# Reciprocal square roots of a transformer block moved from ScalarE and VectorE to one GpSimd power

## The chip, the cores and the metric

The kernel runs on one core of a Trainium2 chip. The metric is the device time of one execution in microseconds (us), taken as the median of several runs.

## The reference

The input `x` is 2 x 1024 tokens of 128 channels. Four residual blocks follow each other, each fed by a layernorm:

```python
x = x + attn_a(layernorm(x))     # local + latent attention, 16 heads of 8
x = x + ffn(layernorm(x))        # the same weights both times
x = x + attn_b(layernorm(x))     # attention over channels, 16 heads of 64
x = x + ffn(layernorm(x))
# layernorm: (x - m) / sqrt(v + 1e-5)
def ffn(x):
    x = x + causal_attention(rmsnorm(x, n1_w))      # 16 heads of 8
    return x + moe(rmsnorm(x, n2_w))                # silu(x up) down, times a gate
# rmsnorm: x * rsqrt(mean(x*x) + 1e-6) * w
def attn_b(x):
    xn = l2norm(x) * dim ** 0.5 * gamma             # l2norm: t / max(sqrt(sum t*t), 1e-12)
    q, k, v = xn @ w_qkv
    q, k = l2norm(q) * exp(temperature), l2norm(k)  # over the tokens
    return softmax(q k^T * 8) v @ w_out
```

Two norms stand in a row in three of the blocks: a layernorm followed at once by an rmsnorm (in `ffn`) or by an l2norm (in `attn_b`). Since the first leaves a mean of zero and a variance of v / (v + 1e-5), both together are one scale for each token.

## The kernel before

The tokens lie in 16 tiles of 128 (8 for each batch element `b`), a token on a partition. Each engine has its instruction stream written out by hand, and semaphores tie them. `X` is the residual stream, `N` the normalised copy, `Z` the layernormed copy that `ffn` adds back, `HT` the transposed copy for TensorE (printed in the trace as `normed_t`).

A norm works on the 8 tiles of one `b` at a time. `moments` on VectorE (lines 993 to 1002) gives mean and variance in `mv`. In `ffn_norm` (L1164) ScalarE takes the root of the variance (`act_root`, L816), VectorE its reciprocal (L1008) and, in two products, the variance after the first norm (L1014, L1015), ScalarE a second root, VectorE a second reciprocal (L1171) and a product (L1172); all are 128 x 8 numbers. `normalise` (L1020) then scales the tiles. GpSimd waits for the first reciprocal and writes `Z` (L1543). This happens for both `b` in both `ffn`, four times. `attn_b` does the same twice (lines 1296 to 1303).

After attention, `ffn` has a norm of its own (called m below): mean squares on VectorE (L1203), a root on ScalarE (L816), a reciprocal on VectorE (L1214), `normalise` (L1023), then transposes on TensorE (L511), the gate (L687) and the up projections (L655), whose banks ScalarE turns through Silu (L868).

Between the norms of `ffn` and m lies the attention core: TensorE makes row maxima (L403, L407, read by VectorE, L1077), scores (L441, L445), which ScalarE exponentiates (L785), and products with the values (L461).

In `attn_b`, VectorE copies the squared norms of q and k, 128 x 520 numbers for each `b`, from PSUM into `nn` (L1312, L1318). ScalarE takes the root (L970), VectorE a maximum with 1e-12 (L1323) and a reciprocal (L1324), and uses them (L1325, L1329). In the trace `nn` has the name of the memory that it shares, `qk_split`. VectorE handles the second `b` only after it is through with the scores of the first.

ScalarE works with function tables: the compiled program holds an `ACT_TABLE_LOAD` wherever Sqrt, Exp and Silu follow each other.

Of the kernel before, what the change touches and what calls it, by code (L numbers as in the profile page):

```python
# [26 lines left out]
P = 128  # L27
# [123 lines left out]
def program(nc, ins, out):  # L151
    x_in = ins["L0_attn_a_x"]
    scratch = nc.dram_tensor("qk_parts", [2, B, H, KBLK, HD, S], BF16, kind="Internal")
    with ExitStack() as ctx:
# [37 lines left out]
        mv = sb("mean_var", [P, TILES, 2])  # L192
        std = sb("std", [P, 2, TILES])
        rstd = sb("rstd", [P, TILES])
        r2 = sb("r2", [P, TILES])
        ms = sb("ms", [P, TILES])
        nscale = sb("nscale", [P, TILES])
        eps = sb("eps", [P, 2])
        tiny = sb("table_out", [P, 1])
# [611 lines left out]

        def act_root(act, s, n, slot, b, src, bias=None, scale=1.0):

            act.wait_ge(s.var, n + 1)
            kw = {} if bias is None else {"bias": bias}
            nc.scalar.activation(std[:, slot, tiles_of(b)], src[:, tiles_of(b)], ACT.Sqrt, scale=scale, **kw).then_inc(s.std, 1)  # L816

        def act_norm_roots(act, s, b, bias, scale):

            act_root(act, s, 2 * b, 0, b, mv[:, :, 1], eps[:, 0:1])  # L820
            act_root(act, s, 2 * b + 1, 1, b, ms, bias, scale)

        def act_copy(act, which, dst):
# [22 lines left out]
        def act_ffn(act, n):  # L846
            s, f_ = sf[n], f"f{n}"
            for b in range(B):
                act_norm_roots(act, s, b, eps[:, 1:2], 1.0)
# [9 lines left out]
            act_root(act, sm[n], 0, 0, 0, ms, eps[:, 1:2])  # L859
            act_copy(act, chunks_of(0), ht)  # L860
            act_root(act, sm[n], 1, 0, 1, ms, eps[:, 1:2])
# [12 lines left out]
            nc.scalar.activation(SR[:, :, :], SR[:, :, :], ACT.Exp).then_inc(s_gx[n], 1)  # L874
            hidden(2)
            hidden(3)

        @block.scalar
        def _(act):
# [31 lines left out]
            for b in range(B):  # L911
                act_root(act, sa, b, 0, b, mv[:, :, 1], eps[:, 0:1])
            act.wait_ge(s_wa, N_A * 16)
# [45 lines left out]

            act_norm_roots(act, sbb, 0, None, float(D))  # L960
            for b in range(B):
                act_copy(act, chunks_of(b), ht)
                bank = toA.take(act)
                nc.scalar.copy(gram[:, b, :], bank[:, 0:D]).then_inc(s_aempty, 1)
                if b == 0:
                    act_norm_roots(act, sbb, 1, None, float(D))
                act_copy(act, range(4), lambda c: TB[b][:, c * CH:(c + 1) * CH])
            for b in range(B):
                act.wait_ge(s_dempty, toD.at["b nk"][2 * b + 1])
                nc.scalar.activation(nn[:, b, :], nn[:, b, :], ACT.Sqrt).then_inc(s_b.root, 1)  # L970
            for b in range(B):
# [11 lines left out]
        def _(dve):  # L983
# [8 lines left out]

            def moments(src, s, n, b):
# [10 lines left out]
                dve.wait_ge(s.var, n + 1)  # L1004

            def layernorm_root(s, n, b):
                dve.wait_ge(s.std, n + 1)
                v.reciprocal(rstd[:, tiles_of(b)], std[:, 0, tiles_of(b)]).then_inc(s.rstd, 1)  # L1008
                dve.wait_ge(s.rstd, b + 1)

            def mean_square(s, b):

                m, r = ms[:, tiles_of(b)], rstd[:, tiles_of(b)]
                link(v.tensor_tensor(m, mv[:, tiles_of(b), 1], r, ALU.mult))  # L1014
                v.tensor_tensor(m, m, r, ALU.mult).then_inc(s.var, 1)  # L1015

# [147 lines left out]
            def ffn_norm(n, b):  # L1164

                s, at = sf[n], tiles_of(b)
                moments(X, s, 2 * b, b)
                layernorm_root(s, 2 * b, b)
                mean_square(s, b)
                dve.wait_ge(s.std, 2 * b + 2)  # L1170
                link(v.reciprocal(r2[:, at], std[:, 1, at]))  # L1171
                link(v.tensor_tensor(nscale[:, at], rstd[:, at], r2[:, at], ALU.mult))  # L1172
                normalise(X, nscale, s, b)
# [10 lines left out]
            def ffn(n):  # L1184
# [14 lines left out]
                def mean_squares(b):  # L1199
                    at = tiles_of(b)  # L1200
                    moments(Z, None, 0, b)
                    link(v.tensor_tensor(ms[:, at], mv[:, at, 0], mv[:, at, 0], ALU.mult))
                    v.tensor_tensor(ms[:, at], ms[:, at], mv[:, at, 1], ALU.add).then_inc(m.var, 1)  # L1203

# [3 lines left out]
                for b in range(B):  # L1208
# [4 lines left out]
                    dve.wait_ge(m.std, b + 1)  # L1213
                    link(v.reciprocal(r2[:, at], std[:, 0, at]))  # L1214
                    normalise(Z, r2, m, b, False)
# [37 lines left out]
            for b in range(B):  # L1253
                moments(X, sa, b, b)
            for b in range(B):
                layernorm_root(sa, b, b)
                normalise(X, rstd, sa, b)
# [35 lines left out]
            for b in range(B):  # L1293
                at = tiles_of(b)
                expert(0, b)
                moments(X, sbb, 2 * b, b)
                layernorm_root(sbb, 2 * b, b)
                mean_square(sbb, b)
                dve.wait_ge(sbb.std, 2 * b + 2)
                link(v.tensor_scalar(r2[:, at], std[:, 1, at], 1e-12, None, ALU.max))  # L1300
                link(v.reciprocal(r2[:, at], r2[:, at]))
                link(v.scalar_tensor_tensor(out=nscale[:, at], in0=rstd[:, at], scalar=float(D) ** 0.5, in1=r2[:, at],
                                            op0=ALU.mult, op1=ALU.mult))
                normalise(X, nscale, sbb, b)
# [5 lines left out]
            for b in range(B):  # L1310
                bank = toD.take(dve)
                v.tensor_scalar(nn[:, b, 0:PAIRS], bank[:, 0:PAIRS], 0.0, None, ALU.max).then_inc(s_dempty, 1)  # L1312
                for i in range(2):
                    bank = toD.take(dve)
                    for h2 in range(2):
# [3 lines left out]
                                               bank[rows, :].rearrange("p (a w e) -> p a w e", w=2, e=BD)[:, :, h2, :],  # L1319
                                               0.0, None, ALU.max)  # L1320
# [130 lines left out]
        def _(pool):  # L1451
# [8 lines left out]
            nc.gpsimd.memset(eps[:, 0:1], 1e-5)  # L1460
            nc.gpsimd.memset(eps[:, 1:2], 1e-6)
            nc.gpsimd.affine_select(out=idf[:, :], in_=idf[:, :], compare_op=ALU.not_equal, fill=1.0, base=0,
# [68 lines left out]
            for b in range(B):  # L1531
# [46 lines left out]
```

## Time and profile before

| | |
|---|---|
| median of 3 runs | 1080.92 us (1078.14 to 1083.13) |
| span of the profiled execution, first to last instruction | 1082.3 us |
| TensorE / VectorE / ScalarE / GpSimd busy | 87% / 63% / 48% / 9% |
| mean granted TensorE clock | 0.921 of full speed |
| `ACT_TABLE_LOAD` instructions in the compiled program | 16 |

The profiled execution has no time of its own beside its span. The span is 1.4 us above the median and inside the range of the three runs, so that sums made on the span carry over to the median to about that much. Busy shares are averages over stages with different limits; what a change is worth is read where it stands.

### The profile page before, as it was taken

To read this page: it belongs to the slowest core of one execution; us is meant where nothing else is said; L and a number is where in the kernel's file an instruction comes from. 1 tells how busy PE (TensorE), PEld (TensorE's weight loads), DVE (VectorE), ACT (ScalarE), POOL (GpSimd) and SP (SyncE) were. 2 spreads that over 40 slices of the span, in tenths; PEclk is the share of its full clock that TensorE was granted. 3 is DMA by queue.
4 is the path that set the end of the run, shared out by engine and by line. 5 is a ranking of instruction groups with operands and counts; after the bars stand their busy time and mean duration, and the time that the engine had idled before them with its cause. 6 is when DMAs were issued, how large, how long until landed. Compare 5 with 4: busy or idle time off the path is not lost.

```text
span 1082.3 us, 20154 instructions
## 1 busy us (share of the span) xinstructions
PE 937.4 (87%) x7261; PEld 524.3 (48%) x7261; DVE 687.1 (63%) x1269; ACT 524.2 (48%) x1017; POOL 98.9 (9%) x115
## 2 busy tenths in 40 slices
PE   1898999998458899999999899467899999999988
PEld 0486666665433344443444577343343444443467
DVE  7974644545876876667764346767776866667152
ACT  1431445454131466665666544132356666666752
POOL 9600000001430000000000000022000000000010
PEclk9867999999675999999999989686799999999999
DMA  5320422110041301110010000006221111110001
GB/s 166 108 59 1 123 60 76 44 46 2 0 132 34 101 24 45 45 45 22 22 45 2 1 1 1 1 9 158 64 60 31 33 29 45 44 44 1 2 1 39
DMA packets 49685, 47.80 MB, mean 44 GB/s; under 512 B 8744, under 2 KB 43216, under 8 KB 49488
## 3 DMA queue, kind: packets, MB, share of 16 engines
q1 hardware_dynamic: 47744, 46.30, 15.6%
q8 instruction: 47, 0.77, 0.3%
q10 hardware_dynamic: 1872, 0.55, 0.3%
q14 instruction: 22, 0.18, 0.1%
HBM read 32.80 MB, written 13.63 MB: 43 GB/s over the span
## 4 chain that ended last, share of the span: by engine, by line
PE 69%; DVE 20%; ACT 5%; issue 4%; DMA 1%; POOL 1%; SPq 0%; DVEq 0%; ACTq 0%
PE pv_bank L461 17%; PE score_bank L441 13%; PE max_bank L403 12%; DVE neg_max L1077 10%; PE score_bank L445 5%; PE max_bank L407 4%; PE max_bank L655 2%; ACT probs L785 2%; PE score_bank L663 2%; PE max_bank L511 2%; DVE normed L1020 1%; PE score_bank L519 1%; DVE stats L996 1%; PE max_bank L534 1%; DVE qk_rest L1042 1%
## 5 line engine op out<-in xcount | busy, mean ns | idle before, releaser
L785 ACT ACTIVATE probs<-score_bank 128x512 f32<-128x512 f32 (+2 forms) x784 | 393.8, 554 | 310.9 <-PE score_bank L445 218.0
L1077 DVE TENSOR_REDUCE neg_max<-max_bank 128x4 f32<-128x1024 f32 (+7 forms) x416 | 417.8, 1046 | 167.5 <-PE max_bank L407 166.9
L403 PE MATMUL max_bank<-k_rows,q_rows 96*128 96x256 bf16 (+3 forms) x1024 | 263.9, 327 | 38.8 <-DVE neg_max L1077 29.6
L441 PE MATMUL score_bank<-q_rows,k_rows 98*128 98x512 bf16 (+3 forms) x1056 | 281.2, 313 | 8.1 <-ACT probs L785 6.3
L461 PE MATMUL pv_bank<-probs,v_group 128*32 128x512 f32 (+3 forms) x2112 | 206.7, 463 | 0.3
L441 PEld LDWEIGHTS score_bank<-q_rows,k_rows 98*128 98x128 bf16 x1056 | 99.5, 99 | 171.9 <-ACT probs L785 85.7
L403 PEld LDWEIGHTS max_bank<-k_rows,q_rows 96*128 96x128 bf16 x1024 | 92.3, 101 | 129.5 <-DVE neg_max L1077 74.5
L407 PE MATMUL max_bank<-causal_n,ident_b 128*128 128x128 bf16 x512 | 109.7, 228 | 0.0
L445 PE MATMUL score_bank<-causal_t,ident_b 128*128 128x128 bf16 x512 | 101.2, 223 | 0.0
L1441 POOL COPY v_group<-v_all 128x288 f32 (+1 forms) x24 | 11.7, 494 | 635.3 <-PE pv_bank L461 623.8
L407 PEld LDWEIGHTS max_bank<-causal_n,ident_b 128*128 128x128 bf16 x512 | 52.0, 102 | 34.5 <-issue 6.8
L461 PEld LDWEIGHTS pv_bank<-probs,v_group 128*32 128x32 f32 x2112 | 41.8, 108 | 51.3 <-issue 23.3
L445 PE MATMUL score_bank<-local_t,ident_b 128*128 128x256 bf16 (+1 forms) x288 | 62.7, 259 | 0.0
L511 PE MATMUL max_bank<-ident_f,normed 128*128 128x128 f32 x96 | 20.8, 353 | 47.9 <-DVE normed L1020 45.5
L407 PE MATMUL max_bank<-local_n,ident_b 128*128 128x256 bf16 (+1 forms) x256 | 59.7, 275 | 0.0
L445 PEld LDWEIGHTS score_bank<-causal_t,ident_b 128*128 128x128 bf16 x512 | 50.9, 99 | 1.8
L1071 DVE COPY neg_max_rows<-max_bank 32x128 bf16<-32x128 bf16 x48 | 10.1, 210 | 54.6 <-PE max_bank L418 54.1
L827 ACT COPY normed_t<-max_bank 128x512 f32<-128x512 f32 x36 | 20.3, 587 | 48.2 <-PE max_bank L511 48.2
L511 PEld LDWEIGHTS max_bank<-ident_f,normed 128*128 128x128 f32 x96 | 13.7, 159 | 55.3 <-issue 42.2
L1543 POOL TENSOR_SCALAR z<-x,mean_var,rstd 128x128 f32<-128x128 f32 x32 | 25.7, 814 | 120.8 <-DVE rstd L1008 120.8
L655 PE MATMUL max_bank<-normed_t,f_up_t 128*128 128x512 f32 x64 | 30.8, 629 | 0.5 <-ACT probs L868 0.5
L445 PEld LDWEIGHTS score_bank<-local_t,ident_b 128*128 128x128 bf16 x288 | 28.6, 99 | 2.6
(260 smaller groups left out, 893.2 us busy)
## 6 DMA issues: line engine op xcount, KB each, us to landing
q_rows<-qk_parts SPq DMA_DIRECT2D x144, 96.0 KB
k_rows<-qk_parts SPq DMA_DIRECT2D x144, 96.0 KB
qk_parts<-qk_split SPq DMA_DIRECT2D x48, 256.0 KB, 3.6
b_qkv_w<-L_attn_b_w_qkv SPq DMA_DIRECT2D x1, 1536.0 KB, 10.3
x<-L_attn_a_x SPq DMA_DIRECT2D x2, 512.0 KB, 5.6
out<-x SPq DMA_DIRECT2D x4, 256.0 KB, 2.3
q_rows<-neg_max_rows SPq DMA_DIRECT2D x48, 8.0 KB
b_out_w<-L_attn_b_w_out SPq DMA_DIRECT2D x1, 512.0 KB, 11.3
```

The costliest lines, as they stand in the source:

```text
L403: mm = nc.tensor.matmul(bank[:, at + k:at + k + w], QA[par][0:MROW, qb // HQ, j, qb % HQ * P:(qb % HQ + 1) * P], KA[par][0:MROW, j, k0 + k ...
L407: mm = nc.tensor.matmul(bank[:, at + nk - m:at + nk], idb[:, :], mask_n[:, mask_n.shape[1] - m:], start=False, stop=True, skip_group_check ...
L441: mm = nc.tensor.matmul(bank[:, at:at + nq], KA[par][:, j, kb * P:(kb + 1) * P], QA[par][:, c, j, q0 - c * CH:q0 - c * CH + nq], start=u = ...
L445: mm = nc.tensor.matmul(bank[:, at:at + mask[1]], idb[:, :], mask_t[:, mask[0]:mask[0] + mask[1]], start=False, stop=True, skip_group_chec ...
L461: mm = nc.tensor.matmul(pv[j * VW:(j + 1) * VW, at:at + nq], VST[par][:, j, kb, :], PR[:, half + j, 0:nq], start=new, stop=last, skip_grou ...
L511: tr = nc.tensor.transpose(bank[:, t * P:(t + 1) * P], src[:, c * TPC + t, :], idf[:, :])
L655: nc.tensor.matmul(bank, f_up[:, f * P:(f + 1) * P], HT[:, c * CH:(c + 1) * CH], start=True, stop=True).then_inc(s_afull, 1)
L663: mm = nc.tensor.matmul(bank[:, t * P:(t + 1) * P], PR[:, c % 2 * G + f, t * P:(t + 1) * P], f_dn[:, f, :], start=f == 0, stop=f == FB - 1)
L785: nc.scalar.activation(PR[:, half + heads[0]:half + heads[0] + nh, 0:nq], st[n % ST_RING][:, 0:nh * nq].rearrange("p (h q) -> p h q", h=nh ...
L827: nc.scalar.copy(dst(c), bank).then_inc(s_aempty, 1)
L1077: v.tensor_reduce(nmax[:, heads[0]:heads[0] + nh, qb], src[:, :, 0:nk], AX.X, ALU.max, negate=True).then_inc(s.mfree, 1)
L1543: last = nc.gpsimd.tensor_scalar(Z[:, t, :], X[:, t, :], mv[:, t, 0:1], rstd[:, t:t + 1], ALU.subtract, ALU.mult)
```

## The change

GpSimd gets an operation `inverse_root`, which is a two-operand `pow` with a constant -0.5.

- In the four norms of `ffn`, VectorE forms `v * (1 + 1e-6) + 1e-11` in one instruction, GpSimd raises it to -0.5, and VectorE normalises. GpSimd also computes the plain layernorm scale for `Z` itself, by one addition and a second `pow`.
- In the two norms of `attn_b` it is a maximum on VectorE and one `pow`.
- In the four norms m, GpSimd takes the `pow` of the mean square. Its addition to `X` (L1550 before), which used to come ahead of that point, now stands behind it.
- The norms of q and k in `attn_b` are a `pow` of 128 x 520 for each `b`; the maximum with 1e-24 is folded into the copy from PSUM.
- The first layernorm of the program keeps Sqrt and reciprocal.

```diff
@@ ScalarE: act_root and act_norm_roots go, with all that calls them @@
-            nc.scalar.activation(std[:, slot, tiles_of(b)], src[:, tiles_of(b)], ACT.Sqrt, scale=scale, **kw).then_inc(s.std, 1)
...
-            for b in range(B):
-                act.wait_ge(s_dempty, toD.at["b nk"][2 * b + 1])
-                nc.scalar.activation(nn[:, b, :], nn[:, b, :], ACT.Sqrt).then_inc(s_b.root, 1)
@@ VectorE, ffn_norm @@
-                moments(X, s, 2 * b, b)
-                layernorm_root(s, 2 * b, b)
-                mean_square(s, b)
-                dve.wait_ge(s.std, 2 * b + 2)
-                link(v.reciprocal(r2[:, at], std[:, 1, at]))
-                link(v.tensor_tensor(nscale[:, at], rstd[:, at], r2[:, at], ALU.mult))
+                moments(X, s, b)
+                v.tensor_scalar(ms[:, at], mv[:, at, 1], 1.0 + 1e-6, 1e-11, ALU.mult, ALU.add).then_inc(s.std, 1)
+                dve.wait_ge(s.rstd, b + 1)
                 normalise(X, nscale, s, b)
@@ VectorE, m @@
                     dve.wait_ge(m.std, b + 1)
-                    link(v.reciprocal(r2[:, at], std[:, 0, at]))
                     normalise(Z, r2, m, b, False)
@@ VectorE, attn_b @@
                 dve.wait_ge(s_b.root, b + 1)
-                link(v.tensor_scalar(nn[:, b, :], nn[:, b, :], 1e-12, None, ALU.max))
-                link(v.reciprocal(nn[:, b, :], nn[:, b, :]))
@@ GpSimd @@
+            def inverse_root(dst, src):
+                return nc.gpsimd.tensor_tensor(dst, src, neg_half[:, :].broadcast_to([P, dst.shape[1]]), ALU.pow)
+
             for n in range(2):
                 for b in range(B):
-                    pool.wait_ge(sf[n].rstd, b + 1)
+                    pool.wait_ge(sf[n].std, b + 1)
+                    inverse_root(nscale[:, tiles_of(b)], ms[:, tiles_of(b)]).then_inc(sf[n].rstd, 1)
+                    link(nc.gpsimd.tensor_scalar(plain[:, tiles_of(b)], mv[:, tiles_of(b), 1], 1e-5, None, ALU.add))
+                    link(inverse_root(rstd[:, tiles_of(b)], plain[:, tiles_of(b)]))
...
+                    pool.wait_ge(sm[n].var, b + 1)
+                    inverse_root(r2[:, tiles_of(b)], ms[:, tiles_of(b)]).then_inc(sm[n].std, 1)
                     pool.wait_ge(ring.empty, ring.at[f"f{n} proj"][-1])
...
+                if n == 0:
+                    for b in range(B):
+                        pool.wait_ge(sbb.std, b + 1)
+                        inverse_root(nscale[:, tiles_of(b)], ms[:, tiles_of(b)]).then_inc(sbb.rstd, 1)
+                    for b in range(B):
+                        pool.wait_ge(s_dempty, toD.at["b nk"][2 * b + 1])
+                        inverse_root(nn[:, b, :], nn[:, b, :]).then_inc(s_b.root, 1)
```

The order of instructions shows three places. First VectorE at the first norm of the first `ffn`, before the change (`stats` and `mean_var` are the moments, `normed` is `N`):

```order
L996 BN_STATS stats<-x 128x6 x8
L999 BN_AGGR mean_var<-stats 128x2 x8
L1008 RECIPROCAL rstd<-std 128x8
L1014 TENSOR_TENSOR ms<-mean_var,rstd 128x8
L1015 TENSOR_TENSOR ms<-ms,rstd 128x8
L1171 RECIPROCAL r<-std 128x8
L1172 TENSOR_TENSOR nscale<-rstd,r 128x8
L1020 TENSOR_SCALAR normed<-x,mean_var,nscale 128x128 x8
```

And the same place of the changed kernel:

```order
L979 BN_STATS stats<-x 128x6 x8
L982 BN_AGGR mean_var<-stats 128x2 x8
L1140 TENSOR_SCALAR ms<-mean_var 128x8
L992 TENSOR_SCALAR normed<-x,mean_var,nscale 128x128 x8
```

Five small instructions between the moments and the scaling have become one, and the wait for ScalarE twice has become a wait for GpSimd once.

Second, ScalarE at norm m of the first `ffn`, before the change, from the end of the attention core to the first Silu (L868):

```order
L791 COPY pv_t<-pv_bank 128x512
L827 COPY normed_t<-max_bank 128x512 x2
L816 ACT_TABLE_LOAD
L816 ACTIVATE std<-ms,eps 128x8
L827 COPY normed_t<-max_bank 128x512 x2
L816 ACTIVATE std<-ms,eps 128x8
L868 ACT_TABLE_LOAD
L868 ACTIVATE probs<-max_bank 128x512 x8
```

And in the changed kernel:

```order
L793 COPY pv_t<-pv_bank 128x512
L818 COPY normed_t<-max_bank 128x512 x4
L856 ACT_TABLE_LOAD
L856 ACTIVATE probs<-max_bank 128x512 x8
```

The four copies now follow each other, and one of the two table loads is gone. Over the whole program 16 table loads have become 9: five at L816 and the two ahead of the first exponential of each `ffn` core (L785) are gone.

Third, GpSimd behind the core of the first `ffn`, in the changed kernel (`r` is the scale of m, `qk_split` is `nn`):

```order
L1503 TENSOR_TENSOR r<-ms,neg_half 128x8
L1521 TENSOR_TENSOR x<-x,z 128x1024
L1503 TENSOR_TENSOR r<-ms,neg_half 128x8
L1521 TENSOR_TENSOR x<-x,z 128x1024
L1503 TENSOR_TENSOR nscale<-ms,neg_half 128x8 x2
L1503 TENSOR_TENSOR qk_split<-qk_split,neg_half 128x520 x2
```

Before the change only the two additions to `x` stood there. The two large powers take the place of a root on ScalarE and, for each `b`, a maximum and a reciprocal on VectorE.

## Rows read from the trace of the kernel before

**Rows 1.** The page, part 1: busy time of each engine.
```profile
PE 937.4 (87%) x7261; PEld 524.3 (48%) x7261; DVE 687.1 (63%) x1269; ACT 524.2 (48%) x1017; POOL 98.9 (9%) x115
```
**Rows 2.** The page, part 4: the chain that ended last, by engine.
```profile
PE 69%; DVE 20%; ACT 5%; issue 4%; DMA 1%; POOL 1%; SPq 0%; DVEq 0%; ACTq 0%
```
**Rows 3.** Timeline, first `ffn` norm: start, duration (us), engine, line, operation, count, [idle before].
```profile
291.93 0.64 DVE L999 BATCH_NORM_AGGREGATE mean_var<-stats 128x2 f32<-128x6 f32 x8
292.60 0.30 ACT L816 ACTIVATE std<-mean_var,eps 128x8 f32<-128x8 f32 x1 [0.40 <-DVE mean_var L999]
293.00 0.20 DVE L1008 RECIPROCAL rstd<-std 128x8 f32<-128x8 f32 x1 [0.43 <-ACT std L816]
...
293.32 6.42 POOL L1543 TENSOR_SCALAR z<-x,mean_var,rstd 128x128 f32<-128x128 f32 x8 [11.67 <-DVE rstd L1008]
...
293.64 0.30 ACT L816 ACTIVATE std<-ms,eps 128x8 f32<-128x8 f32 x1 [0.74 <-DVE ms L1015]
...
294.43 2.29 DVE L1020 TENSOR_SCALAR normed<-x,mean_var,nscale 128x128 f32<-128x128 f32 x8
294.92 2.33 PE L511 MATMUL max_bank<-ident_f,normed 128*128 128x128 f32 x8 [2.40 <-DVE normed L1020]
```
**Rows 4.** Groups by line and form, ScalarE: busy us, mean ns, idle before.
```profile
L816 ACT ACT_TABLE_LOAD x5 | 6.4, 1283 | 0.1
L785 ACT ACT_TABLE_LOAD x2 | 2.6, 1283 | 30.0 <-PE score_bank L445 30.0
```
**Rows 5.** Timeline, first exponential of the first `ffn` core.
```profile
336.33 1.28 ACT L785 ACT_TABLE_LOAD   x1 [15.92 <-PE score_bank L445]
...
338.28 0.61 PE L441 MATMUL score_bank<-q_rows,k_rows 98*128 98x512 bf16 x1 [0.97 <-ACT probs L785]
```
**Rows 6.** Timeline, norm m of the first `ffn`, first `b`.
```profile
611.85 0.17 DVE L1203 TENSOR_TENSOR ms<-ms,mean_var 128x8 f32<-128x8 f32 x1
...
616.80 0.29 DVE L1109 TENSOR_TENSOR attn_out<-pv_bank,rsum 128x128 f32<-128x128 f32 x1
...
617.71 2.00 PE L564 MATMUL score_bank<-f_o_t,normed_t 128*128 128x128 f32 x16
...
618.51 1.28 ACT L816 ACT_TABLE_LOAD   x1
...
620.21 0.20 DVE L1214 RECIPROCAL r<-std 128x8 f32<-128x8 f32 x1 [3.11 <-ACT std L816]
620.44 1.66 DVE L1023 TENSOR_SCALAR normed<-z,r 128x128 f32<-128x128 f32 x8
620.88 1.61 PE L511 MATMUL max_bank<-ident_f,normed 128*128 128x128 f32 x8 [1.17 <-DVE normed L1023]
```
**Rows 7.** Timeline, TensorE in the second `ffn`, up projections.
```profile
1048.69 3.70 PE L655 MATMUL max_bank<-normed_t,f_up_t 128*128 128x512 f32 x8 [0.49 <-ACT probs L868]
```
**Rows 8.** Timeline, TensorE at the second `b` norm of `attn_b`.
```profile
665.57 1.44 PE L511 MATMUL max_bank<-ident_f,normed 128*128 128x128 f32 x8
```
**Rows 9.** Timeline, norms of q and k, first `b`.
```profile
676.67 0.86 DVE L1318 TENSOR_SCALAR qk_split<-score_bank 64x256 f32<-64x256 f32 x2
...
677.57 0.64 ACT L970 ACTIVATE qk_split<-qk_split 128x520 f32<-128x520 f32 x1 [4.09 <-DVE qk_split L1318]
...
678.70 3.40 DVE L1324 RECIPROCAL qk_split<-qk_split 128x520 f32<-128x520 f32 x1
...
682.14 0.17 DVE L1325 SCALAR_TENSOR_TENSOR b_qscale<-qk_split,b_temperature 128x8 f32<-128x8 f32 x1
```
**Rows 10.** Groups by line and form: two-operand instructions on GpSimd and VectorE.
```profile
L1550 POOL TENSOR_TENSOR x<-x,z 128x1024 f32<-128x1024 f32 x4 | 9.4, 2356 | 139.9 <-DVE z L1196 139.9
L1537 POOL TENSOR_TENSOR x<-x,a_out_b 128x2048 f32<-128x2048 f32 x1 | 4.5, 4488 | 0.0
...
L1332 DVE TENSOR_TENSOR qk_split<-qk_split,b_qscale 128x512 f32<-128x512 f32 x2 | 1.4, 691 | 0.1
...
L1014 DVE TENSOR_TENSOR ms<-mean_var,rstd 128x8 f32<-128x8 f32 x6 | 1.0, 167 | 0.2
```

More of the change, by code:

```diff
@@ L192, in program @@
         mv = sb("mean_var", [P, TILES, 2])
-        std = sb("std", [P, 2, TILES])
+        std = sb("std", [P, TILES])
         rstd = sb("rstd", [P, TILES])
+        plain = sb("plain_variance", [P, TILES])
         r2 = sb("r2", [P, TILES])
@@ L197, in program @@
         nscale = sb("nscale", [P, TILES])
-        eps = sb("eps", [P, 2])
+        eps = sb("eps", [P, 1])
+        neg_half = sb("neg_half", [P, 1])
         tiny = sb("table_out", [P, 1])
@@ L810, in act_core @@
             body(GROUPS // 2 - 1, True)
-        def act_root(act, s, n, slot, b, src, bias=None, scale=1.0):
-            act.wait_ge(s.var, n + 1)
-            kw = {} if bias is None else {"bias": bias}
-            nc.scalar.activation(std[:, slot, tiles_of(b)], src[:, tiles_of(b)], ACT.Sqrt, scale=scale, **kw).then_inc(s.std, 1)
-        def act_norm_roots(act, s, b, bias, scale):
-            act_root(act, s, 2 * b, 0, b, mv[:, :, 1], eps[:, 0:1])
-            act_root(act, s, 2 * b + 1, 1, b, ms, bias, scale)
         def act_copy(act, which, dst):
@@ L848, in act_ffn @@
             for b in range(B):
-                act_norm_roots(act, s, b, eps[:, 1:2], 1.0)
                 act_copy(act, chunks_of(b), ht)
@@ L858, in act_ffn @@
             act_copy(act, chunks_of(1), ht)
-            act_root(act, sm[n], 0, 0, 0, ms, eps[:, 1:2])
             act_copy(act, chunks_of(0), ht)
-            act_root(act, sm[n], 1, 0, 1, ms, eps[:, 1:2])
             def hidden(c):
@@ L911, in _ @@
             for b in range(B):
-                act_root(act, sa, b, 0, b, mv[:, :, 1], eps[:, 0:1])
+                act.wait_ge(sa.var, b + 1)
+                nc.scalar.activation(std[:, tiles_of(b)], mv[:, tiles_of(b), 1], ACT.Sqrt, bias=eps[:, 0:1]).then_inc(sa.std, 1)
             act.wait_ge(s_wa, N_A * 16)
@@ L958, in _ @@
             act_ffn(act, 0)
-            act_norm_roots(act, sbb, 0, None, float(D))
             for b in range(B):
@@ L964, in _ @@
                 nc.scalar.copy(gram[:, b, :], bank[:, 0:D]).then_inc(s_aempty, 1)
-                if b == 0:
-                    act_norm_roots(act, sbb, 1, None, float(D))
                 act_copy(act, range(4), lambda c: TB[b][:, c * CH:(c + 1) * CH])
-            for b in range(B):
-                act.wait_ge(s_dempty, toD.at["b nk"][2 * b + 1])
-                nc.scalar.activation(nn[:, b, :], nn[:, b, :], ACT.Sqrt).then_inc(s_b.root, 1)
             for b in range(B):
@@ L991, in link, with moments @@
                 dve.wait_ge(s_dstep, step.n)
-            def moments(src, s, n, b):
+            def moments(src, s, b):
                 for t in range(TPB * b, TPB * (b + 1)):
@@ L1003, in moments @@
                 last.then_inc(s.var, 1)
[L1004 to L1015, printed above, removed]
+                dve.wait_ge(s.var, b + 1)
             def normalise(src, scale, s, b, centre=True):
@@ L1200, in mean_squares @@
                     at = tiles_of(b)
-                    moments(Z, None, 0, b)
+                    moments(Z, None, b)
                     link(v.tensor_tensor(ms[:, at], mv[:, at, 0], mv[:, at, 0], ALU.mult))
-                    v.tensor_tensor(ms[:, at], ms[:, at], mv[:, at, 1], ALU.add).then_inc(m.var, 1)
+                    v.scalar_tensor_tensor(out=ms[:, at], in0=ms[:, at], scalar=1e-6, in1=mv[:, at, 1],
+                                           op0=ALU.add, op1=ALU.add).then_inc(m.var, 1)
                 attention(0)
@@ L1253, in _ @@
             for b in range(B):
-                moments(X, sa, b, b)
+                moments(X, sa, b)
             for b in range(B):
-                layernorm_root(sa, b, b)
+                dve.wait_ge(sa.std, b + 1)
+                link(v.reciprocal(rstd[:, tiles_of(b)], std[:, tiles_of(b)]))
                 normalise(X, rstd, sa, b)
@@ L1295, in _ @@
                 expert(0, b)
[L1296 to L1303, printed above, removed]
+                moments(X, sbb, b)
+                v.tensor_scalar(ms[:, at], mv[:, at, 1], 1e-29 / D, None, ALU.max).then_inc(sbb.std, 1)
+                dve.wait_ge(sbb.rstd, b + 1)
                 normalise(X, nscale, sbb, b)
@@ L1311, in _ @@
                 bank = toD.take(dve)
-                v.tensor_scalar(nn[:, b, 0:PAIRS], bank[:, 0:PAIRS], 0.0, None, ALU.max).then_inc(s_dempty, 1)
+                v.tensor_scalar(nn[:, b, 0:PAIRS], bank[:, 0:PAIRS], 1e-24, None, ALU.max).then_inc(s_dempty, 1)
                 for i in range(2):
@@ L1319, in _ @@
                                                bank[rows, :].rearrange("p (a w e) -> p a w e", w=2, e=BD)[:, :, h2, :],
-                                               0.0, None, ALU.max)
+                                               1e-24, None, ALU.max)
                     last.then_inc(s_dempty, 1)
                 dve.wait_ge(s_b.root, b + 1)
-                link(v.tensor_scalar(nn[:, b, :], nn[:, b, :], 1e-12, None, ALU.max))
-                link(v.reciprocal(nn[:, b, :], nn[:, b, :]))
                 link(v.scalar_tensor_tensor(out=cq[:, b, :], in0=nn[:, b, 0:PAIRS], scalar=8.0, in1=b_tmp[:, :],
@@ L1460, in _ @@
             nc.gpsimd.memset(eps[:, 0:1], 1e-5)
-            nc.gpsimd.memset(eps[:, 1:2], 1e-6)
+            nc.gpsimd.memset(neg_half[:, :], -0.5)
             nc.gpsimd.affine_select(out=idf[:, :], in_=idf[:, :], compare_op=ALU.not_equal, fill=1.0, base=0,
```

## The prediction

> **What bounds the kernel now.** I read the page first. TensorE is busy for 87% of the span, VectorE and ScalarE for far less, and GpSimd for 9% [rows 1]. The chain of work that ended last says the same in another way: 69% of it is TensorE, 20% VectorE, 5% ScalarE and 1% GpSimd [rows 2]. Most of that chain is attention cores, which this change leaves alone. So the change matters only in the short stretches between the cores, where the engines wait for each other, and there I read the timeline, instruction by instruction, with one question: what does the next engine on the chain start on, and how long after its input was final? The reader is to see that a norm is a ladder of tiny instructions, 0.17 to 0.30 us each, with a hand-over of some 0.1 us at each change of engine.
>
> **The four norms ahead of the cores.** In the first, the moments end at 292.57 and the scaling starts at 294.43, which is 1.86 us of ladder; TensorE stands idle for 2.40 us until the first scaled tile [rows 3]. The other three have the same length within 0.02 us. After the change this stretch holds one small VectorE instruction (0.17, as the other small ones), a hand-over to GpSimd (0.12: the reciprocal ends at 293.20 and GpSimd starts at 293.32), one power of 128 x 8, which I call T8, and a hand-over back (0.10, as from ScalarE: 292.90 to 293.00) [rows 3]. With 0.03 of gap behind the moments that is 0.42 + T8, so each place returns 1.44 - T8. All four lie on the chain, since TensorE waits for the scaling and everything up to the core waits for TensorE. GpSimd's work on `Z` starts later by an addition and a second power, which is covered: it takes 6.42 us [rows 3] and is needed only after the core, and GpSimd then waits 4 to 5 us for values before it can stage them. If the two small operations ever took more than those 4 us, the first products with the values would be late.
>
> **The table loads.** A load takes 1.28 us. Seven of 16 vanish, five at L816 and two at L785 [rows 4]. The two at L785 stand at the head of a core. There ScalarE loads the table only when the first score is ready, at 336.33, and TensorE then idles 0.97 us because the score banks are not freed [rows 5]. Without the Sqrt before them these loads go, and each core starts 0.97 us earlier: 1.94 in all. Of the five at L816, the ones ahead of the norms of `ffn` and `attn_b` are hidden, because ScalarE is idle or TensorE is busy with the down projections; I cost them at nothing. The two in m are not hidden.
>
> The Trainium skill ("ScalarE: Activation LUTs", What ACT_TABLE_LOAD costs) puts every switch at 1283 ns plus a drain of about 1380 ns. The trace agrees on the load alone (1283 ns). If a drain came with it, the four loads on the path would return up to 1.38 us more each, an estimate from that page of 5.5 us in all.
>
> **Norm m, first `b`.** The mean square is final at 612.02, but ScalarE reaches the root only behind two copies and the load at 618.51, so VectorE, free at 617.09, waits 3.11 us; TensorE is through with its projection at 619.71 and then idles 1.17 us before the transposes [rows 6]. After the change GpSimd takes the power at once: it has 5 us until VectorE is free, so T8 costs nothing here, and what ends the wait is TensorE itself. That returns 1.17, and 0.3 more because the transposes no longer follow the scaling tile by tile (four of them take 0.8 at the pace of the scaling, 1.66 for eight, and 0.5 at the pace of the projection, 2.00 for 16) [rows 6]. In the second `ffn` the first Silu also comes late, since its table load stands behind the second root, and TensorE idles 0.49 [rows 7]. Sum: 1.5 + 1.5 + 0.5 = 3.5. At the second `b` the up projections lie over the norm, and I cost it at nothing. GpSimd's addition to `X` of 2.36 us [rows 10] moves behind the power; `X` is read 20 us later.
>
> **The two norms of `attn_b`.** The first ends while TensorE is at the down projections: nothing. At the second, TensorE goes into the transposes with no idle time at all [rows 8]; their length of 1.44 shows that they are paced a little by the scaling. I take 0.2.
>
> **The norms of q and k.** This is the one place where the change adds work. Before, the last copy ends at 677.53 and VectorE goes on at 682.14: 4.61 us for root, maximum and reciprocal of 128 x 520 [rows 9]. The second `b` takes the same 4.61. After: 0.12 + T520 + 0.10, where T520 is the power of 128 x 520. VectorE stands behind that wait with the scores of this `b`, and behind them with the copies of the next `b`, on which the second power waits. So the two powers can't overlap, each lies whole on the chain, and TensorE and ScalarE wait for VectorE.
>
> **What a power costs.** No power is in the trace, so I bound it. GpSimd's two-operand instruction takes 2356 ns for 1024 numbers and 4488 for 2048, so 0.23 us and 2.08 ns for each number in a partition [rows 10]. No power can beat that: T520 = 1.31, T8 = 0.24. From the other side, VectorE has one costly function to compare: its reciprocal takes 3.40 us for 520 [rows 9] and 0.20 for 8 [rows 3], 6.25 ns a number, and its two-operand instruction 691 ns for 512 and 167 for 8, 1.04 ns [rows 10]. A reciprocal is thus six plain passes. A power is a logarithm, a product and an exponential. I take 6 + 1 + 6 = 13 plain passes, 27.0 ns a number, as an estimate: T520 = 14.3, T8 = 0.45. It is nearer to the reciprocal than to the plain pass because it can't be one arithmetic step; the rows give no upper end, and I let 68 ns (33 passes) be the end of the range.
>
> **The sum.** With t for the ns of one number:
> four norms -4 x (1.44 - T8); core heads -1.94; m -3.5; `attn_b` -0.2; q and k 2 x (0.22 + T520 - 4.61).
> This is -18.8 + 1.072 t us. At t = 27.0: -4.0 - 1.9 - 3.5 - 0.2 + 19.8 = +10.2 us. On the span of 1082.3 that is 1092.5; on the median of 1080.9 it is 1091. The two differ by less than the runs do among each other. Break-even is t = 17.5 ns, a T520 of 9.3 us.
>
> **The rivals.**
> *Faster, the power is nearly a plain pass.* For it: GpSimd's arithmetic is a program, and a well filled loop may hide much of it behind its 2.08 ns a number; every one of the small ladders shortens whatever t is. Against it: VectorE needs six passes for less. At t = 2.08 the sum is -16.6 and the time 1064. It decides below t = 12.5 ns (T520 of 6.7 us), where the gain passes 5.4 us.
> The Trainium skill ("GPSIMD Engine Reference", Engine selection) has elementwise work on VectorE, with GpSimd about two times slower for two operands. On a plain pass the rows agree (2.08 against 1.04 ns), and if the rule covered the power too, it would be this rival, near 1064.
> *No change that can be measured.* Half a per cent, 5.4 us, is about what this kernel's runs can tell. One costly function instead of two, t of 12.5 to 22.6 ns, lands between 1075.5 and 1086.3: the ladders pay for the powers.
> *Much slower.* Numbers treated in small lots, with special cases looked at one by one, t above 68 ns: above 1135. Nothing in the rows speaks for it, and nothing excludes it.
> *The loads are worth more than their 1.28 us*, with the drain: 1085.5. Against it: the load at 618.51 is followed by the root with nothing between (VectorE's wait ends at 620.21, which is load, root and hand-over) [rows 6]. 3 in 100.
>
> **Chances.** Forecast, slower by over 0.5% through the two large powers: 0.47, of it 0.10 above 1135. Within 0.5%: 0.20. Faster by over 0.5%: 0.33, of it 0.07 below 1066. The range of 1066 to 1135 leaves out 0.17; the forecast's own range is 1086 to 1135.
>
> **What would show it.** In the changed kernel's profile: seven table loads gone; the stretch from the moments to the scaling 0.9 us instead of 1.86 at the four norms; VectorE's 3.11 us wait in m gone and TensorE's transposes straight behind its projection; no idle TensorE of 0.97 at the head of a core. Against that, two GpSimd instructions of some 14 us in `attn_b`, with VectorE idle for as long in front of L1288, and nearly all of the added time in that one stretch. The prediction is wrong if these two take under 9 us. It is also wrong if a power of 128 x 8 has a large fixed cost: above 1.44 us the four norms lose instead of gaining, and above 5 us m does too.

## The result and the profile after

The changed kernel takes 1227.86 us (1227.55 to 1232.63), the kernel before 1080.48 us in the same comparison: a ratio of 1.136 (95% interval 1.1319 to 1.14), so 147 us slower. I had forecast 1091 us in a range of 1066 to 1135. The direction was right, the size was not, by a factor of more than ten.

The page of the changed kernel, parts 1 and 4, answers to [rows 1, 2]:

```profile
PE 931.0 (76%) x7261; PEld 521.6 (42%) x7261; DVE 679.4 (55%) x1235; ACT 509.9 (41%) x992; POOL 290.8 (24%) x135
...
PE 60%; DVE 17%; POOL 15%; issue 4%; ACT 3%; DMA 1%; SPq 0%; ACTq 0%; DVEq 0%
```

GpSimd was 1% of the chain and is now 15% of a longer one. Every other engine's busy time has become a little less, in microseconds too, so as a sum no other engine's work became slower. The groups by line and form on GpSimd give the price of every power:

```profile
L1503 POOL TENSOR_TENSOR qk_split<-qk_split,neg_half 128x520 f32<-128x520 f32 x2 | 166.7, 83365 | 18.1 <-DVE qk_split L1283 18.1
...
L1503 POOL TENSOR_TENSOR nscale<-ms,neg_half 128x8 f32<-128x8 f32 x6 | 9.9, 1647 | 75.5 <-DVE ms L1140 46.4 <-DVE ms L1267 29.0
...
L1503 POOL TENSOR_TENSOR rstd<-plain_variance,neg_half 128x8 f32<-128x8 f32 x4 | 6.7, 1672 | 0.3
L1503 POOL TENSOR_TENSOR r<-ms,neg_half 128x8 f32<-128x8 f32 x4 | 6.6, 1649 | 136.5 <-DVE ms L1172 136.5
```

The two large powers take 83.37 us each. The small ones take 1.65. A line through both is 0.37 us plus 159.6 ns for each number of a partition, 77 times GpSimd's plain pass of 2.08 ns [rows 10].

The timeline shows the first large one, with what waits behind it; it answers to [rows 9]:

```profile
672.72 83.37 POOL L1503 TENSOR_TENSOR qk_split<-qk_split,neg_half 128x520 f32<-128x520 f32 x1 [13.16 <-DVE qk_split L1283]
756.12 0.17 DVE L1288 SCALAR_TENSOR_TENSOR b_qscale<-qk_split,b_temperature 128x8 f32<-128x8 f32 x1 [83.48 <-POOL qk_split L1503]
...
757.07 1.97 PE L719 MATMUL score_bank<-b_qkv_w,pv_t 128*64 128x64 f32 x32 [80.82 <-DVE qk_split L1292]
...
761.00 83.36 POOL L1503 TENSOR_TENSOR qk_split<-qk_split,neg_half 128x520 f32<-128x520 f32 x1 [4.91 <-DVE qk_split L1283]
```

VectorE stands for 83.48 us, then handles the scores of this `b` and copies the next, and the second power starts 4.9 us after the first has ended. The two powers do not overlap.

Setting the two timelines beside each other at points that both have, the 148.6 us between the spans (1082.3 and 1230.9) fall so:

| stretch | before, ends at | after, ends at | difference of the stretch |
|---|---|---|---|
| start to the first `ffn` moments | 292.57 | 293.55 | +1.0 (no changed work in it) |
| to the first mean square of m | 612.02 | 612.02 | -1.0 |
| to the last q and k copy, first `b` | 677.53 | 672.60 | -4.9 |
| to the use of the norms, second `b` | 691.54 | 844.39 | +157.8 |
| to the second mean square of m | 1032.35 | 1184.92 | -0.3 |
| to the end | 1082.3 | 1230.9 | -4.0 |

So one stretch cost 157.8 us, and the rest was some 9 shorter. Not all of these 9 are the change's doing: the experiment on norm m below takes them apart.

The small ladder, which answers to [rows 3], on VectorE and GpSimd:

```profile
292.91 0.64 DVE L982 BATCH_NORM_AGGREGATE mean_var<-stats 128x2 f32<-128x6 f32 x8
293.58 0.17 DVE L1140 TENSOR_SCALAR ms<-mean_var 128x8 f32<-128x8 f32 x1
293.83 1.66 POOL L1503 TENSOR_TENSOR nscale<-ms,neg_half 128x8 f32<-128x8 f32 x1 [11.20 <-DVE ms L1140]
...
295.53 2.14 DVE L992 TENSOR_SCALAR normed<-x,mean_var,nscale 128x128 f32<-128x128 f32 x8 [1.78 <-POOL nscale L1503]
```

From 293.55 to 295.53 are 1.98 us, where it was 1.86. Two roots on ScalarE and five small instructions on VectorE, 1.52 us of work together, have been replaced by one small instruction and one power, and the power alone takes 1.66. And norm m, which answers to [rows 6]:

```profile
612.10 1.66 POOL L1503 TENSOR_TENSOR r<-ms,neg_half 128x8 f32<-128x8 f32 x1 [61.05 <-DVE ms L1172]
...
617.14 1.66 DVE L995 TENSOR_SCALAR normed<-z,r 128x128 f32<-128x128 f32 x8
...
617.72 2.00 PE L566 MATMUL score_bank<-f_o_t,normed_t 128*128 128x128 f32 x16
...
619.55 1.04 PE L513 MATMUL max_bank<-ident_f,normed 128*128 128x128 f32 x8
```

Here the power ends at 613.76, 3.4 us before VectorE could use it. VectorE no longer waits, and the transposes start straight behind the projection. This is where a slow but free engine pays.

### The profile page after: what moved, and what is told of

The parts are those of the page before. It is cut to its first block, busy times and chain, and to the rows that moved or that the text cites. A ratio compares the mean times of both kernels' runs of the same rounds, so it can differ in the third digit from the quotient of the medians.

```text
span 1230.9 us, 20109 instructions
## 1 busy us (share of the span) xinstructions
PE 931.0 (76%) x7261; PEld 521.6 (42%) x7261; DVE 679.4 (55%) x1235; ACT 509.9 (41%) x992; POOL 290.8 (24%) x135
## 4 chain that ended last, share of the span: by engine, by line
PE 60%; DVE 17%; POOL 15%; issue 4%; ACT 3%; DMA 1%; SPq 0%; ACTq 0%; DVEq 0%
PE pv_bank L463 15%; POOL qk_split L1503 14%; PE score_bank L443 11%; PE max_bank L405 11%; DVE neg_max L1049 9%; PE score_bank L447 4%; PE max_bank L409 4%; PE max_bank L657 2%; ACT probs L787 2%; PE score_bank L665 2%; DVE normed L992 1%; PE max_bank L513 1%; DVE qk_split L1019 1%; PE max_bank L536 1%; DVE qk_rest L1014 1%
## 5 line engine op out<-in xcount | busy, mean ns | idle before, releaser
L1503 POOL TENSOR_TENSOR qk_split<-qk_split,neg_half 128x520 f32<-128x520 f32 x2 | 166.7, 83365 | 18.1 <-DVE qk_split L1283 18.1
L956 ACT ACTIVATE qk_split<-qk_split 128x512 f32<-128x512 f32 x2 | 1.3, 630 | 177.0 <-DVE qk_split L1297 177.0
L729 PE MATMUL max_bank<-b_out_w,qk_split 64*64 64x128 f32 x64 | 5.7, 346 | 90.0 <-DVE qk_split L1303 90.0
L719 PE MATMUL score_bank<-b_qkv_w,pv_t 128*64 128x64 f32 x64 | 3.1, 271 | 80.8 <-DVE qk_split L1292 80.8
```

Source lines behind the costliest of these rows:

```text
L1503: return nc.gpsimd.tensor_tensor(dst, src, neg_half[:, :].broadcast_to([P, dst.shape[1]]), ALU.pow)
```

## The experiments

Two theories stood after the result. A: the two large powers are the whole loss, their price goes by the number of elements, and everything else in the change is a small gain. Against it: the small powers or what they do to GpSimd's queue cost too; or the wide power is dear for its values, its repeated exponent or its many partitions.

**The norms of q and k put back.** The changed kernel, with this edit (and the wait for GpSimd's root kept as a wait for ScalarE's):

```diff
-                        inverse_root(nn[:, b, :], nn[:, b, :]).then_inc(s_b.root, 1)
+                nc.scalar.activation(nn[:, b, :], nn[:, b, :], ACT.Sqrt).then_inc(s_b.root, 1)
...
                 dve.wait_ge(s_b.root, b + 1)
+                link(v.reciprocal(nn[:, b, :], nn[:, b, :]))
```

> The changed kernel with the norms of q and k back on ScalarE and VectorE (root, then reciprocal; the clamp stays folded into the copy), all small powers kept. Theory A (the two large powers lie whole on the chain, 157.8 us between them, and all the rest of the change is a gain): 1227.9 - 157.8 = 1070, plus 1.3 for a Sqrt table load that now stands on the chain ahead of the first root and minus 0.9 for the two clamps that stay folded, so about 1070.5 and a ratio to before of 0.991. Rival B (the small powers of 1.65 us, above the 1.44 at which the four norms break even, eat what the table loads return): no change, 1078 to 1083. Rival C (part of the added time is something else, such as TensorE's clock after the long idle stretches): above 1083.

Measured: 1069.38 us (1064.91 to 1072.75), ratio 0.9895 (0.9858 to 0.9932). That is theory A, and rivals B and C are out: without the two large powers the change is a gain of 1%. One term of the expectation was wrong on the way. The Sqrt table load does not stand on the chain, because ScalarE takes it before it waits for VectorE:

```profile
660.48 1.28 ACT L956 ACT_TABLE_LOAD   x1
664.55 0.64 ACT L956 ACTIVATE qk_split<-qk_split 128x520 f32<-128x520 f32 x1 [2.78 <-DVE qk_split L1286]
```

**Only the large powers.** The kernel before, with the norms of q and k moved the other way:

```diff
-                nc.scalar.activation(nn[:, b, :], nn[:, b, :], ACT.Sqrt).then_inc(s_b.root, 1)
-                link(v.tensor_scalar(nn[:, b, :], nn[:, b, :], 1e-12, None, ALU.max))
-                link(v.reciprocal(nn[:, b, :], nn[:, b, :]))
+                        nc.gpsimd.tensor_tensor(nn[:, b, :], nn[:, b, :], neg_half[:, :].broadcast_to([P, NW]),
+                                                ALU.pow).then_inc(s_b.root, 1)
```

The maximum is folded into the copy here too.

> The kernel before with nothing changed but the norms of q and k, which become the two large powers. Theory A: 1080.5 + 157.8 = 1238, since both powers lie whole on the chain. Rival C (a part of the 157.8 comes from the small powers or from their effect on GpSimd's queue): clearly under 1238.

Measured: 1236.97 us (1235.0 to 1243.06), ratio 1.1456 (1.1398 to 1.1515), 156 us above before. Alone they cost more than the whole change did, and the difference of about 9 us is what the rest returns, by two medians that each vary by several us.

**Half the width.** The changed kernel, with the power over the first 260 of the 520 numbers alone; ScalarE and VectorE take the others meanwhile:

```diff
-                        inverse_root(nn[:, b, :], nn[:, b, :]).then_inc(s_b.root, 1)
+                        inverse_root(nn[:, b, 0:HALF], nn[:, b, 0:HALF]).then_inc(s_b.root, 1)
+                nc.scalar.activation(nn[:, b, HALF:], nn[:, b, HALF:], ACT.Sqrt).then_inc(s_rt, 1)
+                link(v.reciprocal(nn[:, b, HALF:], nn[:, b, HALF:]))
```

> The changed kernel with the power over the first 260 of the 520 numbers; the other 260 take root and reciprocal on ScalarE and VectorE meanwhile. Theory A with a cost by the number, 0.37 us + 159.6 ns for each number of a partition (the line through the two measured durations 1.65 us at 8 and 83.37 us at 520): a power of 41.9 us, and a time of 1227.9 - 2 x 41.5 = 1145. Rival D (the wide power is dear for its values or its fixed part, so that halving the width does not halve it): a power far from 42 us and a time far from 1145.

Measured: 1148.58 us (1142.96 to 1148.99), ratio 1.0624 (1.0574 to 1.0673). Groups by form, GpSimd:

```profile
L1510 POOL TENSOR_TENSOR qk_split<-qk_split,neg_half 128x260 f32<-128x260 f32 x2 | 83.6, 41812 | 18.1 <-DVE qk_split L1288 18.1
```

The power takes 41.8 us, where the line gave 41.9. Halving the width halves it, and the time follows: the expected 1145 lies inside the range of the runs, 3.6 us under their median.

**What the price depends on.** The first experiment's kernel, with nine powers of several shapes behind the last work (the expectation counts eleven; the edit has nine):

```diff
+            for p, m in ((128, 32), (128, 64), (128, 128), (16, 128), (8, 128), (64, 128)):
+                power(p, m, neg_half[0:p, :].broadcast_to([p, m]))
+            power(128, 96, ex[:, 0:96])
+            link(nc.gpsimd.memset(ex, 1.0))
+            power(128, 72, ex[:, 0:72])
+            link(nc.gpsimd.tensor_tensor(ot[:, 0:88], ex[:, 0:88], ex[:, 0:88], ALU.pow))
```

> The first experiment's kernel with eleven more powers on GpSimd behind its last work, on scratch data (a square plus 0.001), to read their durations. Theory A, by the number and nothing else: width 32, 64 and 128 on 128 partitions take 5.5, 10.6 and 20.8 us; width 128 on 16, 8 and 64 partitions takes 20.8 too, as all partitions go in step; a stored exponent in place of the repeated one (width 96) takes 15.7; exponent 1.0 (width 72) takes 11.9; base and exponent 1.0 (width 88) take 14.4. Rival D (the values count): the last two much shorter. Rival E (partitions of a group go one after the other): 8 partitions take half of 16. Rival F (the repeated exponent is what is slow): width 96 much under 15.7.

The kernel took 1185.49 us in its one run, which says nothing here. The groups by form, with busy time and mean ns, are what it was for:

```profile
L1539 POOL TENSOR_TENSOR z<-z,neg_half 128x128 f32<-128x128 f32 x1 | 20.7, 20726 | 0.1
L1539 POOL TENSOR_TENSOR z<-z,neg_half 64x128 f32<-64x128 f32 x1 | 20.7, 20709 | 0.1
L1539 POOL TENSOR_TENSOR z<-z,neg_half 8x128 f32<-8x128 f32 x1 | 20.7, 20707 | 0.1
L1539 POOL TENSOR_TENSOR z<-z,neg_half 16x128 f32<-16x128 f32 x1 | 20.7, 20705 | 0.1
L1539 POOL TENSOR_TENSOR z<-z 128x96 f32<-128x96 f32 x1 | 15.7, 15656 | 0.1
L1539 POOL TENSOR_TENSOR z<-z,neg_half 128x64 f32<-128x64 f32 x1 | 10.5, 10520 | 0.1
L1539 POOL TENSOR_TENSOR z<-z,neg_half 128x32 f32<-128x32 f32 x1 | 5.4, 5443 | 0.1
```

and from the timeline of the same kernel the two with a plain exponent:

```profile
1157.02 11.87 POOL L1539 TENSOR_TENSOR z<-z 128x72 f32<-128x72 f32 x1
1168.96 14.36 POOL L1546 TENSOR_TENSOR z<-z 128x88 f32<-128x88 f32 x1
```

All of them lie on the line within 1%. The number of partitions changes nothing from 8 to 128, so rival E is out; a stored exponent costs what a repeated one does, so F is out; an exponent of 1.0 (width 72) and a base of 1.0 (width 88) are not treated specially, so D is out. The price is 160 ns for each number of a partition and nothing else that I varied.

**Norm m alone.** The kernel before, with only the m roots as GpSimd powers (VectorE adds the 1e-6 in the instruction that it had there, and GpSimd's addition to `X` stands behind the power):

```diff
-            act_root(act, sm[n], 0, 0, 0, ms, eps[:, 1:2])
-            act_root(act, sm[n], 1, 0, 1, ms, eps[:, 1:2])
-                    link(v.reciprocal(r2[:, at], std[:, 0, at]))
+                    pool.wait_ge(sm[n].var, b + 1)
+                    nc.gpsimd.tensor_tensor(r2[:, tiles_of(b)], ms[:, tiles_of(b)],
+                                            neg_half[:, :].broadcast_to([P, TPB]), ALU.pow).then_inc(sm[n].std, 1)
```

> The kernel before with nothing changed but the four norms m, which become powers of 128 x 8 on GpSimd (1.65 us each). Theory A: the wait of 3.11 us at the first b goes, and the whole gain seen between the mean square of m and the end of each ffn in the changed kernel comes from here, 4.9 us in the first and 4.0 us in the second, so 1080.7 - 8.9 = 1072 and a ratio of 0.992. Rival B: only what TensorE waited there (1.17 + 0.3 in each, 0.5 in the second) is returned, as the prediction had it, 1077.2 and 0.997; the rest of the 8.9 us came from elsewhere in the change.

Measured: 1075.42 us (1070.54 to 1085.23), ratio 0.9928 (0.99 to 0.9955), between the two theories: a gain of 5.4 us and not of 8.9. The reason shows when the stretch from the mean square of m to the first down projection is taken from every profile. Where TensorE has its full granted clock throughout, it is 23.01 us with the old m (three places in two kernels) and 20.69 to 20.72 with a new one, so 2.32 us a place. Some executions have a stretch at the lower clock in it, and then it is longer in either kind: 23.95 to 25.58 with the old m, some 22.4 with the new. The windows show it for the same 15 us of the kernel before and of the one after (the columns are busy time of PE, PEld, DVE, ACT and POOL, then the granted clock, the busy share of the DMA engines and GB/s):

```profile
620.00:635.00 15.00, 14.12 (x45) 8.74 (x46) 7.74 (x40) 7.38 (x13) 2.35 (x1) 0.77 0.00 1
```

```profile
620.00:635.00 15.00, 14.47 (x82) 10.12 (x81) 9.03 (x49) 9.51 (x15) 3.97 (x2) 1.00 0.00 1
```

The clock of the first is a mean of full speed and the lower of TensorE's two levels. The kernel with only the large powers, which has the old m, kept 1.00 in this place and took 23.01 us, so the old m does not need a dip. Whether it makes one more likely is open: the dip is in three of the six places with the old m and in three of the twelve with a power in m. What is left behind the second m, from the first down projection to the end, has the same work in both kernels and differs in the same way:

```profile
1055.36:1082.30 26.94, 23.04 (x146) 19.02 (x145) 8.08 (x43) 6.04 (x10) 0.00 (x0) 0.94 0.13 40
```

```profile
1205.61:1230.90 25.29, 21.41 (x146) 17.39 (x145) 8.07 (x43) 6.05 (x10) 0.00 (x0) 0.97 0.15 42
```

So of the 4.9 and 4.0 us of the ledger above, 2.3 each are norm m; 2.6 in the first and 1.7 in the second come from the longer time at the lower clock in that one execution of the kernel before.

**The Exp table loaded early.** The kernel before, with one instruction added:

```diff
                 act_norm_roots(act, s, b, eps[:, 1:2], 1.0)
+                if b == 1:
+                    nc.scalar.activation(tiny[:, :], eps[:, 0:1], ACT.Exp)
```

> The kernel before with one ScalarE exponential of a single column added behind the last root ahead of each ffn core, so that the Exp table is loaded while ScalarE waits anyway; no GpSimd power. Theory A: the load at the head of each core leaves the chain, 0.97 us each by TensorE's wait and at most 1.28, so 1080.7 - 1.9 to 2.6 = 1078.5, ratio 0.998. Rival: the core heads are bound by something else (the row maxima on VectorE), and nothing changes.

Measured: 1078.49 us (1074.55 to 1080.18), ratio 0.9973 (0.9953 to 0.9992): 2.3 us faster, inside the expected 1.9 to 2.6. The loads at the head of the cores were on the chain. In the second `ffn`, from the scaling of the second `b` to the first exponential are 24.53 us, where the kernel before takes 25.81 at nearly the same mean clock (0.64 and 0.63): 1.28 less, which is the load. It now runs where ScalarE waits anyway:

```profile
730.09 1.28 ACT L851 ACT_TABLE_LOAD   x1
731.38 0.20 ACT L851 ACTIVATE table_out<-eps 128x1 f32<-128x1 f32 x1
```

No GpSimd is needed to remove the loads from the chain. Taken alone, m returns 5.4 us and the two loads 2.3, and the four norms lose some 0.5: 7.2 us. The rest of the change returned 9.1 by the second experiment and 11.3 by the first, where 0.9 of it are the folded maxima. The interval of the first, 7.3 to 15.3 us, is wide enough for this difference, and no run shows it to be more than that.

**The root ahead of the copies.** The kernel before, with one line moved, so that ScalarE takes the root of m while it waits for TensorE:

```diff
+            act_root(act, sm[n], 0, 0, 0, ms, eps[:, 1:2])
             act_copy(act, chunks_of(1), ht)
-            act_root(act, sm[n], 0, 0, 0, ms, eps[:, 1:2])
```

> The kernel before with one line moved: at m, first b, ScalarE takes the root ahead of the two copies instead of behind them. No power on GpSimd. Theory G (the gain at m is one of order on ScalarE, whichever engine computes the root): the first part of the gain comes back, VectorE's wait of 3.11 us is gone and TensorE keeps its clock in the first ffn, 1080.7 minus 6 to 8.9 = 1073 or so. Rival H (it takes a free engine: the table load and the root delay the copies that follow them): TensorE waits for the copies instead, and the gain is under 3 us.

Measured: 1075.83 us (1070.4 to 1085.21), ratio 0.9954 (0.9925 to 0.9983). The 4.98 us under before are between the two expectations, but the trace settles the mechanism:

```profile
606.83 1.28 ACT L816 ACT_TABLE_LOAD   x1
608.12 0.30 ACT L816 ACTIVATE std<-ms,eps 128x8 f32<-128x8 f32 x1
...
611.18 0.59 ACT L827 COPY normed_t<-max_bank 128x512 f32<-128x512 f32 x1 [2.75 <-PE max_bank L511]
...
611.97 1.66 DVE L1023 TENSOR_SCALAR normed<-z,r 128x128 f32<-128x128 f32 x8
```

The root runs while ScalarE would be idle, the copies still wait for TensorE (2.75 us) and not the other way round, and VectorE's wait is gone. The stretch to the down projections is 20.69 us in both `ffn`, the same as with GpSimd. Theory G holds: what the change gained at m is a matter of order. Its 6 to 8.9 us had the dip of the clock in them; at full clock the two places are worth 4.6.

**One root for both norms.** To the first experiment's kernel, in place of the powers ahead of the cores (and likewise in `attn_b`, with the early Exp load):

```diff
-                v.tensor_scalar(ms[:, at], mv[:, at, 1], 1.0 + 1e-6, 1e-11, ALU.mult, ALU.add).then_inc(s.std, 1)
-                dve.wait_ge(s.rstd, b + 1)
+                nc.scalar.activation(std[:, tiles_of(b)], mv[:, tiles_of(b), 1], ACT.Sqrt, bias=eps[:, 1:2],
+                                     scale=1.0 + 1e-6).then_inc(s.std, 1)
+                dve.wait_ge(s.std, b + 1)
+                link(v.reciprocal(nscale[:, at], std[:, at]))
```

> The first experiment's kernel (norms of q and k on ScalarE and VectorE, m on GpSimd) with the two norms in a row ahead of the cores and in attn_b taken as one root on ScalarE and one reciprocal on VectorE, in place of a GpSimd power, and the Exp table loaded early ahead of each core. By the ladder, 0.03 + 0.30 + 0.10 + 0.20 + 0.03 = 0.66 us from the moments to the scaling in place of 1.98 at the four norms (5.3 us) and 0.9 in place of 2.1 at the last norm of attn_b (1.2), and no Sqrt table load ahead of the first q and k root (1.3): theory A gives 1069.4 - 7.8 = 1061.6, ratio 0.982. Rival: these stretches are covered by something else, and it stays at 1069.

Measured: 1066.17 us (1060.15 to 1074.75), ratio 0.9857 (0.981 to 0.9903), the best of all. It beats the kernel before clearly. Against the first experiment's kernel the intervals overlap (3.2 us between the medians), so the expected 7.8 us are not shown as a sum, and 1.3 of them were the table load that was never on the chain. The ladder is shown:

```profile
293.63 0.30 ACT L841 ACTIVATE std<-mean_var,eps 128x8 f32<-128x8 f32 x1
294.02 1.67 POOL L1521 TENSOR_TENSOR rstd<-plain_variance,neg_half 128x8 f32<-128x8 f32 x1
294.03 0.20 DVE L1156 RECIPROCAL nscale<-std 128x8 f32<-128x8 f32 x1 [0.44 <-ACT std L841]
294.27 2.14 DVE L1007 TENSOR_SCALAR normed<-x,mean_var,nscale 128x128 f32<-128x128 f32 x8
```

From the end of the moments at 293.59 to the scaling are 0.68 us, in place of 1.86 before and 1.98 in the changed kernel. That this shortens the chain shows where the clock is equal: in the second `ffn`, from the first moments to the mean square of m, here and in the first experiment's kernel:

```profile
702.76:1018.00 315.24, 286.60 (x2184) 129.80 (x2184) 210.88 (x321) 179.19 (x358) 22.08 (x28) 0.94 0.17 45
```

```profile
697.91:1015.49 317.58, 286.72 (x2184) 129.63 (x2184) 210.67 (x320) 177.12 (x354) 24.55 (x30) 0.94 0.16 44
```

Two ladders that are 1.3 us shorter each take 2.34 us off. In the first `ffn`, where this kernel had the lower mean clock (0.95 and 0.96), it is only 0.35. The one power left here, for `Z`, runs beside the scaling, where nobody waits for it.

## Why the prediction was wrong

- **What bounds the stretches** was right. The norms of q and k are one serial chain for each `b`, and each large power lay on it whole. With the measured T520 of 83.37 the prediction's own term 2 x (0.22 + T520 - 4.61) gives 157.96; the ledger has 157.78.
- **The price of a power is the step that failed.** The prediction took 13 plain passes, 27.0 ns a number, as a logarithm, a product and an exponential, the first and the last at the weight of VectorE's reciprocal, and let 68 ns end the range. It is 159.6 ns, 77 passes. The rows bounded it only from below; the central value was carried over from another function on another engine, and the upper end of 68 ns had no row behind it. The rival that happened, much slower, had a chance of 0.10. With the measured prices put in, the sum is +0.8 - 1.9 - 3.5 - 0.2 + 158.0 = +153 us, against 147 measured and 148.6 between the two profiles. Of the 4.6 us to the latter, 3.7 are at m (7.2 between these profiles, with the dip of the clock) and 0.4 at the four norms.
- **The four norms.** The break-even of 1.44 us for T8 was put rightly, and T8 came out at 1.65 in place of 0.45: the places lose 0.10 to 0.14 us each, where a gain of 1.0 each was forecast. The hand-overs were a little shorter than taken (0.08 to GpSimd for 0.12, 0.04 back for 0.10).
- **The core heads** were right: 1.9 forecast, 2.3 measured alone (0.9 to 5.1 by the interval).
- **Norm m** was right in its mechanism, and also in that T8 is covered there. Its size was taken at 3.5 and is 2 x 2.32 = 4.6 at full clock: TensorE's wait of 0.49 for the first Silu, seen only in the second `ffn`, is in both when the clock is full (the kernel with only the large powers has it in the first), and the transposes got 0.57 us shorter (1.61 to 1.04), where 0.3 was taken.
- **What was expected in the changed profile** came partly: seven loads gone, m without its wait, nearly all added time in one stretch. The 0.9 us at the norms and the two instructions of 14 us did not.
- **The Trainium skill** ("ScalarE: Activation LUTs", What ACT_TABLE_LOAD costs) puts a drain of about 1380 ns beside each load of 1283 ns. The rows agree on the load. In the kernel with the root moved ahead, the load runs from 606.83 to 608.11 and the root starts at 608.12; and taking the load out of the head of the second core shortened it by 1.28 us, where load and drain together would be 2.66 by an estimate from that page, if all of it lay on the chain. No run here shows the drain.
- **The Trainium skill's choice of engine** ("GPSIMD Engine Reference", Engine selection) puts elementwise work on VectorE, with GpSimd about two times slower for two operands. That agrees with the rows for a plain pass (2.08 against 1.04 ns). Carried over to the power it was the rival near 1064 us, and that did not happen: the power takes 77 plain passes.

## What to carry to other kernels

An operation that no row shows has no upper bound from rows of another engine. When a change puts 520 of them in each partition on the chain, measure one first, and price it by its width. Here a power is affordable only at a width of 8 and where there is slack of 1.65 us, as in m. Two norms in a row fold into one root whichever engine takes it, and a wait behind a table load is often a matter of order: move the root into the idle time ahead, and load the next table before anyone waits for it.

## What the runs showed of the hardware

- GpSimd's `pow` of float32 takes 0.37 us plus 160 ns for each number of a partition, whatever the partitions (8 to 128), the exponent and the base that were tried. No run tried another type or another form of the instruction.
- It leaves VectorE alone: the scaling beside a power takes 2.14 us for eight tiles, as it does in `attn_b` with GpSimd idle, while beside GpSimd's writing of `Z` it took 2.29 [rows 3]. GpSimd's addition to `X`, in contrast, hits VectorE hard when it falls beside the scaling of m, as it does in the changed kernel at the second `b` (eight tiles take 1.66 us elsewhere):

```profile
624.89 2.35 POOL L1521 TENSOR_TENSOR x<-x,z 128x1024 f32<-128x1024 f32 x1
624.96 3.74 DVE L995 TENSOR_SCALAR normed<-z,r 128x128 f32<-128x128 f32 x8 [1.76 <-POOL r L1503]
```

  This cost nothing, since TensorE was at the up projections: the stretch to the down projections is 20.70 us, and 20.69 in the kernel with the root moved ahead, where the addition stands elsewhere and the scaling takes 1.66. But the prediction had the addition's move at nothing without looking at what it would then stand beside.
- Whether a table load is on the chain depends on where it stands to the wait: ahead of it at L956 of the first experiment, where it ran in idle time, and behind it at the head of the cores [rows 5].
- Executions of one kernel differ by up to 15 us here (1070.40 to 1085.21 with the root ahead of the copies), part of it ahead of the first `ffn` (its first moments end between 287.83 and 300.56 us in the ten profiles, with the same work up to there), part of it in stretches at TensorE's lower clock that come in some executions and not in others.
